# Prefix projections limited by the decay table, a block-diagonal state, and eight staging buffers in a fused linear-attention and expert layer

### What does this kernel compute?

```python
qkv = silu(layernorm(x) @ qkv_w.T)               # q, k, v per head
def step(state, blk):                            # a scan over the blocks of 256 tokens
    qi, ki, vi = blk
    aw = einsum('bhid,bhjd->bhij', qi, ki) * dd                       # decay inside the block
    intra = einsum('bhij,bhjd->bhid', aw, vi)
    inter = einsum('bhid,bhde->bhie', qi * qd_, state)
    new_state = state * bd_ + einsum('bhsd,bhse->bhde', ki * kd_, vi)
    return (new_state, intra + inter)
# slope of head h: 2**(-(h+1)/4); qd, kd, dd, bd = exp(-slope * distance)
x = x + (sigmoid(layernorm(x) @ gate_w.T) * rmsnorm(attn)) @ out_w.T
x = x + moe(layernorm(x))
```

### What was edited?

The prefix is projected only for those groups, token blocks and 128-column chunks (two heads each) where the fp32 table kdP has an entry other than zero; the order of the groups becomes 2, 3, 1, 0. With this table, groups 2 and 3 keep everything. Group 1 keeps columns 256 to 511 of block 0, 128 to 511 of blocks 1 and 2, and all of the other blocks. Group 0 drops blocks 0 to 3, and keeps columns 384 to 511 of block 4, 256 to 511 of block 5, and all of blocks 6 and 7. 56 units are left. All 32 prefix slabs are still loaded.

The bf16 copy of the state becomes block diagonal, 128x128 for two heads, zeroed once; one 128x128 product takes the place of two 64x64 ones, and the mix's matmuls are issued in another order.

The eight prefix rows get a staging buffer each (the four new ones in R1), and are requested ahead of the constants; GpSimd requests its fifth slab only when row 5 has landed.

```diff
+    xstage += [R1[:, i * 4096:(i + 1) * 4096].bitcast(F32) for i in range(4)]
...
+    alive = np.any(kdP_h.reshape(128, 8, 16, 2) != 0.0, axis=(0, 3))
+    GROUPS = (2, 3, 1, 0)
+    def first_chunk(n, tc):
+        live = [c for c in range(4) if alive[tc, n * 4 + c]]
+        return live[0] if live else 4
+    PREFIX = [(kind, n, tc) for n in GROUPS for kind in ("kp", "vp") for tc in range(8) if first_chunk(n, tc) < 4]
+    UNITS = len(PREFIX)
+    KEYS_DONE = {n: sum(k == "kp" and GROUPS.index(m) <= GROUPS.index(n) for k, m, _ in PREFIX) for n in GROUPS}
...
-        def token_rows(key, bank, stat, slab4, ready=None, shape=None, bias=None):
+        def token_rows(key, bank, stat, slab4, ready=None, bias=None, c0=0):
...
-                w = slab_ready(slab4(kc // 4))[:, (kc % 4) * 512:(kc % 4 + 1) * 512]
...
-                m = t.matmul(dst, stat(kc), w, start=(kc == 0), stop=(kc == 15 and bias is None))
+                w = slab_ready(slab4(kc // 4))[:, (kc % 4) * 512 + c0:(kc % 4 + 1) * 512]
+                m = t.matmul(P[:, c0:512], stat(kc), w, start=(kc == 0), stop=(kc == 15 and bias is None))
...
             for c in range(4):
-                for tc in range(8):
+                reach = [tc for tc in range(8) if alive[tc, n * 4 + c]]
+                for tc in reach:
...
+            v0 = 2 * blk * 512 + c * 128
             for hs in range(2):
                 b0 = hs * 64
-                v0 = 2 * blk * 512 + c * 128 + b0
-                t.matmul(PC[b0:b0 + 64, 0:256], v_tm[:, v0:v0 + 64], awT[i % 2][:, hs * 384:hs * 384 + 256],
-                         start=True, stop=False, tile_position=(0, 64) if hs == 1 else None, skip_group_check=True)
-                t.matmul(PC[b0:b0 + 64, 128:256], v_tm[:, v0 + 512:v0 + 576],
+                t.matmul(PC[b0:b0 + 64, 0:256], v_tm[:, v0 + b0:v0 + b0 + 64], awT[i % 2][:, hs * 384:hs * 384 + 256],
+                         start=True, stop=False, tile_position=(0, b0), skip_group_check=True)
+            for hs in range(2):
+                b0 = hs * 64
+                t.matmul(PC[b0:b0 + 64, 128:256], v_tm[:, v0 + 512 + b0:v0 + 576 + b0],
                          awT[i % 2][:, hs * 384 + 256:hs * 384 + 384],
-                         start=False, stop=False, tile_position=(0, 64) if hs == 1 else None, skip_group_check=True)
-                m = t.matmul(PC[b0:b0 + 64, 0:256], S_bf[b0:b0 + 64, (n * 4 + c) * 64:(n * 4 + c + 1) * 64],
-                             qqd[b0:b0 + 64, c * 1024 + blk * 256:c * 1024 + (blk + 1) * 256],
-                             start=False, stop=True, tile_position=(64, 64) if hs == 1 else None,
-                             skip_group_check=True)
+                         start=False, stop=False, tile_position=(0, b0), skip_group_check=True)
+            m = t.matmul(PC[:, 0:256], S_bd[:, (n * 4 + c) * 128:(n * 4 + c + 1) * 128],
+                         qqd[:, c * 1024 + blk * 256:c * 1024 + (blk + 1) * 256],
+                         start=False, stop=True, skip_group_check=True)
...
-            v.tensor_copy(S_bf[:, ch * 64:(ch + 1) * 64], S_sb[:, ch * 64:(ch + 1) * 64]).then_inc(sbf_done, 1)
+            for b0 in (0, 64):
+                m = v.tensor_copy(S_bd[b0:b0 + 64, ch * 128 + b0:ch * 128 + b0 + 64],
+                                  S_sb[b0:b0 + 64, ch * 64:(ch + 1) * 64])
+            m.then_inc(sbf_done, 1)
...
-        for key in keys[:32]:
+        for j, key in enumerate(keys[:32]):
+            if j == 4:
+                g.wait_ge(*staged(5))
             load_slab(key)
...
         load_x(0)
         s.dma_start(out=ident_b[:, :], in_=ident_b_h).then_inc(ident_in, 16)
-        for i in range(1, 4):
+        for i in range(1, 8):
             load_x(i)
         for dst, src in consts:
             s.dma_start(out=dst[:, :], in_=src).then_inc(const_in, 16)
-        for i in range(4, 8):
+        for i in range(8, 12):
             load_x(i)
...
-        for i in range(8, 16):
+        for i in range(12, 16):
             load_x(i)
```

More of the change, by code:

```diff
@@ L174, in build_nc @@
         S_sb = sb_a("S_sb", [128, 1024], F32)
-        S_bf = sb_a("S_bf", [128, 1024], BF16)
+        S_bd = sb_a("S_bd", [128, 2048], BF16)
         ddT = sb_a("ddT", [128, 3072], BF16)
@@ L230, in build_nc @@
     const_in = sem("const_in")
-    x_in = [sem(f"x_in{i}") for i in range(4)]
+    x_in = [sem(f"x_in{i}") for i in range(8)]
+    sbd_clear = sem("sbd_clear")
     slot_in = [sem(f"slot_in{i}") for i in range(len(SLOT))]
@@ L278, in build_nc @@
     slabs = []
-    for n in range(4):
+    for n in GROUPS:
         slabs += [(("kp", n, q), wkr_h[n, q]) for q in range(4)]
@@ L323, in build_nc, with prefix_piece, staging, staged @@
     STAT_AT = {26: (12, 13), 30: (14, 15)}
-    def prefix_unit(u):
-        return ("kp" if u // 8 % 2 == 0 else "vp", u // 16, u % 8)
+    def prefix_piece(u):
+        kind, n, tc = PREFIX[u]
+        c0 = first_chunk(n, tc)
+        buf = (kp if kind == "kp" else vp)[GROUPS.index(n) % 2]
+        return buf[:, tc * 512 + c0 * 128:(tc + 1) * 512], c0 * 128
+    def staging(i):
+        return xstage[i] if i < 8 else xstage[i % 4]
+    def staged(i):
+        return (x_in[i], 16) if i < 8 else (x_in[i % 4], 16 * (i // 4))
     def events_at(u):
@@ L437, in prefix_proj @@
         def prefix_proj(u):
-            kind, n, tc = prefix_unit(u)
+            kind, n, tc = PREFIX[u]
             if u < 8:
@@ L443, in prefix_proj @@
                        lambda kc: R2[:, kc * 1024 + tc * 128:kc * 1024 + (tc + 1) * 128],
-                       lambda q: (kind, n, q))
+                       lambda q: (kind, n, q), c0=prefix_piece(u)[1])
         def prefix_states(n):
             wait_freed(t, ("vp", n, 7))
-            t.wait_ge(kkd_done, 8 * (n + 1))
+            t.wait_ge(kkd_done, KEYS_DONE[n])
             begin("PC", ("S", n))
+            g2 = GROUPS.index(n) % 2
             for c in range(4):
-                for tc in range(8):
+                reach = [tc for tc in range(8) if alive[tc, n * 4 + c]]
+                for tc in reach:
                     m = t.matmul(PC[:, c * 128:(c + 1) * 128],
-                                 kp[n % 2][:, tc * 512 + c * 128:tc * 512 + (c + 1) * 128],
-                                 vp[n % 2][:, tc * 512 + c * 128:tc * 512 + (c + 1) * 128],
-                                 start=(tc == 0), stop=(tc == 7))
+                                 kp[g2][:, tc * 512 + c * 128:tc * 512 + (c + 1) * 128],
+                                 vp[g2][:, tc * 512 + c * 128:tc * 512 + (c + 1) * 128],
+                                 start=(tc == reach[0]), stop=(tc == 7))
             m.then_inc(full["PC"], 1)
@@ L464, in tensor_program @@
         prefix_proj(7)
-        for u in range(8, 64):
+        for u in range(8, UNITS):
             prefix_proj(u)
@@ L469, in tensor_program @@
             if u in (17, 33, 49):
-                prefix_states(u // 16 - 1)
+                prefix_states(GROUPS[u // 16 - 1])
         wait_freed(t, ("lnT", 15, 1))
@@ L551, in tensor_program @@
                     t.wait_ge(const_in, CONSTS)
-                    prefix_states(3)
+                    prefix_states(GROUPS[3])
                 if u in (10, 12, 14, 16):
@@ L689, in tensor_program @@
                            lambda kc: R3[:, kc * 1024 + tc * 128:kc * 1024 + (tc + 1) * 128],
-                           lambda q: ("dn", NE, n, q), None, None, lambda P: down_bias(P, n, tc))
+                           lambda q: ("dn", NE, n, q), None, lambda P: down_bias(P, n, tc))
                 turn_db += 1
@@ L697, in ln_stats @@
             b = i % 4
-            v.wait_ge(x_in[b], 16 * (i // 4 + 1))
+            v.wait_ge(*staged(i))
             for n in range(4):
-                m = v.bn_stats(stl[:, b * 24 + n * 6:b * 24 + (n + 1) * 6], xstage[b][:, n * 512:(n + 1) * 512])
+                m = v.bn_stats(stl[:, b * 24 + n * 6:b * 24 + (n + 1) * 6], staging(i)[:, n * 512:(n + 1) * 512])
             m.then_inc(sem_, 1)
@@ L722, in vector_program @@
         v.memset(nF[:, :], 1.0).then_inc(tab_clear, 1)
+        v.memset(S_bd[:, :], 0.0).then_inc(sbd_clear, 1)
         def own_stats(i):
@@ L743, in keep_state @@
             wait_freed(v, ("S", n))
-            v.tensor_copy(S_bf[:, n * 256:(n + 1) * 256], S_sb[:, n * 256:(n + 1) * 256]).then_inc(sbf_done, 1)
+            v.wait_ge(sbd_clear, 1)
+            for b0 in (0, 64):
+                m = v.tensor_copy(S_bd[b0:b0 + 64, n * 512:(n + 1) * 512].rearrange("p (c j) -> p c j", j=128)
+                                  [:, :, b0:b0 + 64],
+                                  S_sb[b0:b0 + 64, n * 256:(n + 1) * 256].rearrange("p (c j) -> p c j", j=64))
+            m.then_inc(sbf_done, 1)
         for i in range(8, 12):
@@ L748, in vector_program @@
         v.wait_ge(const_in, CONSTS)
-        for u in range(64):
-            kind, n, tc = prefix_unit(u)
+        for u in range(UNITS):
+            kind, n, tc = PREFIX[u]
             if kind == "kp":
```

(29 more changed lines are left out.)

### What did one profiled run look like?

The page is one execution under the profiler, slowest core; times in us unless marked ns, Lnnn a source line. Parts: engine busy times, 40 slices in busy tenths (PEclk is TensorE's granted clock), DMA queues, the critical chain, the costliest instruction groups (busy, mean ns, idle before and its releaser), DMA issues.

```text
span 2619.5 us, 49297 instructions; the slowest of 8 cores (2563.4 to 2619.5 us)
## 1 busy us (share of the span) xinstructions
PE 2327.9 (89%) x18489; PEld 1395.0 (53%) x18510; DVE 692.2 (26%) x1138; ACT 526.0 (20%) x605; POOL 560.7 (21%) x798
## 2 busy tenths in 40 slices
PE   4999999999999978999999567578886889998799
PEld 2454444444444443444875555558756579585333
DVE  3341023233342442111023022130231311413244
ACT  3341111111223031111220311302203013031000
POOL 0000100000100003011124326144261441523400
PEclk8999999999999997999999556568986789999799
DMA  8664643423468065754877998989999899899998
GB/s 204 150 129 66 104 75 63 78 61 49 86 108 198 17 205 73 109 106 79 132 135 150 165 167 153 170 151 167 174 182 177 155 164 171 161 172 175 200 265 244
DMA packets 126146, 365.92 MB, mean 140 GB/s; under 512 B 33131, under 2 KB 33755, under 8 KB 121834
## 3 DMA queue, kind: packets, MB, share of 16 engines
q0 software_dynamic: 98096, 285.43, 64.0%
q1 hardware_dynamic: 27836, 77.34, 9.1%
HBM read 605.90 MB, written 79.73 MB: 262 GB/s over the span
## 4 chain that ended last, share of the span: by engine, by line
PE 73%; DMA 15%; another core or an unknown queue 4%; issue 3%; DVE 3%; SPq 2%; ACT 1%; DVEq 0%; ACTq 0%; POOL 0%; POOLq 0%
PE PE L379 11%; PE PD L379 11%; PE PE L427 6%; PE PD L427 6%; PE PD L394 6%; PE PE L394 6%; PE PA L394 5%; DMA slot<-i_wdn 4%; PE PE L407 4%; DMA slot<-i_wgt 4%; PE PA L407 4%; PE PD L407 4%; PE PT L420 3%; DMA slot<-i_wup 2%
## 5 line engine op out<-in xcount | busy, mean ns | idle before, releaser
L379 PE MATMUL PD<-R,slot 128*128 128x0 bf16 (+1 forms) x3232 | 324.3, 261 | 73.0 <-issue 30.6
L379 PE MATMUL PE<-R,slot 128*128 128x0 bf16 (+1 forms) x3232 | 322.1, 260 | 46.2 <-DMA slot<-i_wgt 24.0
L379 PEld LDWEIGHTS PD<-R,slot 128*128 128x128 bf16 x3232 | 249.3, 107 | 133.9 <-issue 79.6
L379 PEld LDWEIGHTS PE<-R,slot 128*128 128x128 bf16 x3232 | 247.1, 107 | 109.7 <-issue 56.8
L1155 POOL DMA_INDIRECT eo_d<-eoS,dstI x224 | 221.6, 989 | 261.2 <-DVE eoS L988 226.5
L982 DVE TENSOR_TENSOR R<-R 128x1024 bf16<-128x1024 bf16 x112 | 77.5, 692 | 630.7 <-ACT R L1018 630.7
L1018 ACT ACTIVATE R<-PD,bupP 128x1024 bf16<-128x1024 f32 x56 | 62.4, 1114 | 576.6 <-PE PD L379 548.0
L407 PE MATMUL PD<-slot,R 128*128 128x0 bf16 x976 | 113.7, 250 | 15.2 <-DMA slot<-i_wdn 10.4
L407 PE MATMUL PA<-slot,R 128*128 128x0 bf16 x992 | 111.5, 247 | 10.4 <-DMA slot<-i_wdn 6.8
L407 PE MATMUL PE<-slot,R 128*128 128x0 bf16 x976 | 113.4, 252 | 6.9 <-issue 3.5
L784 DVE TENSOR_TENSOR awT<-PA,ddT 128x768 bf16<-128x768 f32 x64 | 61.3, 958 | 213.4 <-PE PA L486 212.8
(11 more groups left out here) (263 smaller groups left out, 3010.4 us busy)
## 6 DMA issues: line engine op xcount, KB each, us to landing
slot<-i_wdn POOLq DMA_DIRECT2D x92, 512.0 KB
slot<-i_wup POOLq DMA_DIRECT2D x90, 512.0 KB
slot<-i_wgt POOLq DMA_DIRECT2D x88, 512.0 KB
ep<-eo_d SPq DMA_DIRECT2D x64, 256.0 KB, 9.0
ring<-i_wgt POOLq DMA_DIRECT2D x24, 512.0 KB
ring<-i_wup POOLq DMA_DIRECT2D x22, 512.0 KB
ring<-i_wdn POOLq DMA_DIRECT2D x20, 512.0 KB
R<-i_xp SPq DMA_DIRECT2D x8, 1024.0 KB, 12.6
```

The lines of the kernel that those rows point to most:

```text
L379: m = t.matmul(dst, w[:, kc * 128:(kc + 1) * 128], mov, start=(kc == 0), stop=(kc == 15))
```

### How fast was the old version?

| | |
|---|---|
| time, median of 3 runs | 2645.84 us (2642.89 to 2908.11) |
| profiled execution, span of the slowest core (7) | 2619.5 us; no separate time of this execution is recorded |
| spans of the 8 cores | 2563.4 to 2619.5 us |
| TensorE busy (matmuls) | 2327.9 us, 89% of the span |
| VectorE, ScalarE, GpSimd busy | 692.2, 526.0, 560.7 us |
| granted TensorE clock, mean of core 7 | 0.900 of full speed |
| chain of waits, by engine | TensorE 73%, DMA 15% |
| TensorE busy from 0 to 20, 20 to 40, 40 to 60, 60 to 80 us | 1.86, 15.41, 6.71, 16.72 us |
| TensorE busy from 100 to 400 us | 299.07 us, granted clock 1.00 |

### Did it help?

New time over old: 0.9645, so faster.

The kernel after takes 2553.2 us (median; 2546.53 us at the lowest) against 2644.36 us before in the same session; the ratio is 0.9645, interval 0.959 to 0.970, which is 79 to 108 us less.

A forecast was written before the change was run, and what follows sets the result against it. The prediction took the kernel up to 380 us to be bound by TensorE, whose matmuls follow one another. Its terms, 44 - 3 + 12 + 26 = 79 us less, gave 2567 us, range 2545 to 2594 us.

The forecast's parts named there:

- 44 us less prefix work: Prefix projection on TensorE: eight dropped units 27.6 us, narrow units about 15, state products 1.3; together 44 us less.
- 3 us of waiting for group 0's value slabs: Prefix, group 0: value slabs requested only after group 1's values, keys covering 10 us rather than 28; 3 us lost.
- 12 us from the start: Start of prefix: with eight buffers rows come successively, bound by transfers; 12 us of VectorE's 14.38 us gap return.
- 26 us from the mix: Mix: one state product replaces two, column halves overlap; 1.01 to about 0.6 us, 26 us over 64 mixes, otherwise 10.
- The strongest way to the other side: Whole kernel: no column-half overlap (10 us), no start gain, 6 us value-slab wait, slower clock; about 2600 us, within 2% (0.10).

### Why was the prediction right in its time, and wrong in two of its steps?

The forecast was 2567 us (2545 to 2594), faster by over 2%; measured were 2553.2 us. The main cause of the gain is that TensorE, which was busy for 299 of the 300 us from 100 to 400 us and takes everything in one order, needs less time for the same result: it is through with the attention at 718.2 us instead of 802.2 (medians over the cores). Of these 84 us, 45.1 lie in the prefix (with the shorter projections alone it was done 32.9 us earlier, with the early rows alone 12.8) and 37.7 in the attention, which took 378.9 us instead of 416.6, with the whole change and with the new mix alone. The forecast's terms summed to 79.

**44 us less prefix work: right.** The eight dropped units at 3.45 us, the narrow ones and the shorter state products were worth 44 us. With the prefix cut alone the own projections began 32.9 us earlier, and with the wait in group 0 taken away from the kernel after 9.1 us more came back; that is 42.

**3 us of waiting for group 0's value slabs: mis-sized, 9 us.** The mechanism was right. The slabs are requested when group 1's last value unit is done, group 0's keys cover only 11 us (219.12 to 230.23), and the DMA engines, full by the profile, need 16 (220.86 to 236.86). The sum counted a wait, but not what comes behind it. On core 0 TensorE was idle for 1.87 and 3.03 us (4.9 in all; 2.0 to 6.3 over the cores) with 0.6 us of work between, and from 235 to 241 us the profile shows its clock at 0.50 (1.2 GHz), so that eight 256-column matmuls took 1.87 us instead of 1.04. Requested 30 us earlier, into memory of their own, the same slabs cost nothing: 238.3 us instead of 247.4 to the end of the prefix.

**12 us from the start: right in size, and partly right in its reason.** With the eight staging buffers and the early rows alone the prefix was done 12.8 us earlier. The gap of 14.38 us, in which VectorE waited for row 4 behind sixteen constants, is gone. What bounds now is a transfer, as forecast, but of weights: TensorE waits 6.25 us for the last slab of keys (5.18 us with the early rows alone, 2.53 before), and VectorE waits 7.45 us for TensorE.

**26 us from the mix: mis-sized, 38 us, and its reason was wrong in one point.** The value and state products of a mix were to fall from 1.01 to 0.6 us; they fell to 0.41. The 0.6 did not follow from its own rows: overlapped value products at 0.28 us and one state product at 0.22 make 0.50 us, or 33 us in 64 mixes, and without overlap 0.78 us, 15 us and not 10. The rest, down to 0.41, is a state product that takes 0.12 us and not 0.22.

The forecast said that the halves gain as they now alternate. They do overlap, but alternating is not what does it: with the value products issued half by half, the rest as after, the products still took 0.41 us and the attention 379.1 us. What counted is that no 64x64 state product stands between the halves, and how often the shape of the array's tiles changes. With two 64x64 state products behind all value products they took 0.51 us and the attention 384.6, so 32 of the 37.7 us come from that place, and 5.7 from the block-diagonal form.

The traces give the parts. TensorE passes 512 columns in 0.216 us, so a half's 384 value columns are 0.16 us and 256 state columns 0.11. Before, value products held it for 0.28 us and a state product for 0.22, each some 0.12 above its columns, and each time the tile's shape changed behind it (128x64 to 64x64 and back). After, both halves' values together take 0.28 to 0.29, once 0.12 above; the state product, which the 128x128 product follows in the same shape, takes 0.12, only 0.01 above. Three shape changes fewer (3 x 0.12, an estimate from these rows), one half's values (0.16) and one state product (0.11) make 0.63 us; measured are 0.60, times 64. That the products write to one PSUM bank is not what costs: the scores, which go to another bank than the product ahead of them, pay as much (384 columns a half, both halves in 0.27 us, from 386.07 to 386.34 before), and the projections' 128x128 products, which all accumulate in one bank, pay nothing (0.216 us for 512 columns).

The Trainium skill, page "TensorEngine Tiling (Array Packing)", section Key Properties, states that changing the tiling mode, not just the tile, drains TensorE, and that different tiles can load and multiply in parallel. The traces agree with both: 0.10 to 0.12 us at each change of shape, and two tiles of one shape in the time of one. By that page the state products were to be moved out from between the value products first, which is what brought 32 us here.

**The strongest way to the other side, about 2600 us, did not come.** It needed three things: no overlap of the column halves, no gain at the start as rows and slabs share full DMA queues, and 6 us lost on the value slabs with a lower clock behind. The last came true, with 9 us. The column halves overlapped, and the start gained, though the wait for the key slab did grow from 2.53 to 6.25 us.

**What stays open.** The whole gained 94 us (79 to 108), the stages up to the attention 84. The difference is within the interval. The expert stage, first to last down slab, took 1078 and 1098 us (medians of the two dies) in the one trace of the kernel before, 1110 and 1087 after, and 1102 to 1109 and 1072 to 1090 in the six experiments, which have the same experts. The traced execution of the kernel before was the odd one: its dies took 2580.7 and 2607.0 us, those of three other executions, in other sessions, 2611 to 2621 and 2582 to 2589. Against these, the kernel after, with 2536 to 2538 and 2502 to 2509 us in three executions, is 73 to 85 and 74 to 87 us shorter. So the 84 us reach the end, as forecast, and no gain of the experts is shown. Why the dies stood the other way round in that one execution is not known.

### What carries over to other kernels?

Where heads of 64 are packed on one array, group the products by the shape of their tiles: each change of shape cost 0.10 to 0.12 us here, as much as some 240 to 280 columns of work, and a product of another shape between two halves also kept these from overlapping; 64 such mixes made 38 us. When a stage is shortened, look at what it used to hide: a prefetch that is released by the stage before it now comes late, and its price is the wait and the slower clock behind it (on core 0, 8.3 us for 4.9 us of idle time). Judge small gains by the stage in which they arise, in every core's trace, as the total of this kernel moves by 10 to 20 us for other reasons.

### What did the runs show of the hardware?

- Matmuls on the two column halves of the array run side by side even when the instructions of one half are issued all ahead of the other's: 768 columns in 0.28 to 0.29 us, with either order.
- Two 64x64 products on opposite corners, rows and columns both different, held TensorE 0.23 us together, one alone 0.22 us, though both write the same PSUM bank, in different partitions.
- A change of the tiles' shape between two products cost 0.10 to 0.12 us at full clock, whether they wrote one PSUM bank or two.
- After waits of 1.87 and 3.03 us with 0.6 us of work between, the granted clock was 0.50 from 235 to 241 us, where TensorE had begun to work again at 236.86, and 1.00 from 242 us; before the waits it was 1.00.
- The dies differ with the same work: the expert stage took 1102 to 1110 us on die 0 and 1072 to 1090 us on die 1 in seven traces, and 1078 and 1098 us in the trace of the kernel before.
